# Squares of an input tile on ScalarE: two tiles ahead instead of three, over 15 channel chunks instead of 16

**Trace summary.** The page is one execution under the profiler, slowest core; times in us unless marked ns, Lnnn a source line. Parts: engine busy times, 40 slices in busy tenths (PEclk is TensorE's granted clock), DMA queues, the critical chain, the costliest instruction groups (busy, mean ns, idle before and its releaser), DMA issues.

```text
span 3230.9 us, 59195 instructions; the slowest of 8 cores (3225.6 to 3230.9 us)
## 1 busy us (share of the span) xinstructions
PE 3164.9 (98%) x20825; PEld 1535.3 (48%) x20825; DVE 1753.7 (54%) x2308; ACT 1708.1 (53%) x1988; POOL 142.7 (4%) x197
## 2 busy tenths in 40 slices
PE   6988999999999999999999999999999989999999
PEld 4776744444444444444444444444444434444444
DVE  2777511247677767766776776776777771000100
ACT  2444300057877777777777778778778770000000
POOL 2000000000000000000000000000000000000000
PEclk9999999999999999999999999999999999999999
DMA  9554653421220220230221212212203165766651
GB/s 154 102 98 92 118 86 71 67 21 16 32 24 13 32 27 13 24 35 13 24 29 19 24 19 29 24 16 32 24 13 32 28 157 111 144 139 146 145 124 59
DMA packets 165818, 191.97 MB, mean 59 GB/s; under 512 B 105504, under 2 KB 126240, under 8 KB 156832
## 3 DMA queue, kind: packets, MB, share of 16 engines
q0 software_dynamic: 133264, 130.17, 28.8%
q1 hardware_dynamic: 32272, 58.02, 5.9%
HBM read 285.29 MB, written 24.64 MB: 96 GB/s over the span
## 4 chain that ended last, share of the span: by engine, by line
PE 90%; ACT 3%; DVE 2%; issue 2%; DMA 2%; POOL 0%; DVEq 0%; another core or an unknown queue 0%; ACTq 0%; SPq 0%; POOLq 0%
PE sps L923 14%; PE sps L1106 14%; PE avps L951 14%; PE fps L862 9%; PE sps L934 8%; PE fps L1027 8%; PE fps L984 7%; PE fps L996 5%; PE sps L1114 3%; PE fps L1008 3%; ACT sqx L688 2%; DMA w_kva_bf<-w_kva 1%; DVE X L486 1%; PE sps L796 1%; PE sps L795 1%
## 5 line engine op out<-in xcount | busy, mean ns | idle before, releaser
L779 ACT ACTIVATE PT<-sps,grow 128x1024 bf16<-128x1024 f32 x1024 | 1097.9, 1111 | 444.9 <-PE sps L934 314.2
L554 DVE TENSOR_TENSOR acc<-acc,PT 128x1024 f32<-128x1024 f32 x896 | 1096.8, 1224 | 433.2 <-ACT PT L779 410.6
L951 PE MATMUL avps<-PT,V1h 128*128 128x512 bf16 x2048 | 606.2, 379 | 0.3 <-ACT PT L779 0.3
L923 PE MATMUL sps<-qnopeT,knopeT 128*128 128x512 bf16 x2048 | 544.3, 378 | 11.2 <-ACT PT L779 11.1
L1027 PEld LDWEIGHTS fps<-wkvb,k_cnT 128*128 128x128 bf16 x4096 | 250.4, 98 | 163.9 <-issue 105.2
L923 PEld LDWEIGHTS sps<-qnopeT,knopeT 128*128 128x128 bf16 x2048 | 186.4, 97 | 284.1 <-issue 100.0
L658 DVE TENSOR_TENSOR stage<-sps,xres 128x512 f32<-128x512 f32 x64 | 44.3, 692 | 498.3 <-PE sps L1114 275.6
L1027 PE MATMUL fps<-wkvb,k_cnT 128*128 128x128 bf16 x4096 | 313.0, 220 | 0.0
L934 PE MATMUL sps<-qropeM,ropeP 64*128 64x512 bf16 x2048 | 310.0, 381 | 0.9 <-DMA qropeM<-qrot 0.9
L862 PE MATMUL fps<-X,wcol 128*128 128x512 bf16 x1280 | 280.5, 379 | 0.0
L984 PE MATMUL fps<-k_cnT,wkvb 128*128 128x512 bf16 x1024 | 263.3, 380 | 0.1
(11 more groups left out here) (150 smaller groups left out, 2779.0 us busy)
## 6 DMA issues: line engine op xcount, KB each, us to landing
X<-xb POOLq DMA_DIRECT2D x29, 1024.0 KB, 9.4
wo<-w_o POOLq DMA_DIRECT2D x7, 4096.0 KB, 30.6
wcol<-wcols POOLq DMA_DIRECT2D x20, 1024.0 KB, 9.0
xres<-x SPq DMA_DIRECT2D x64, 256.0 KB, 3.7
out<-stage SPq DMA_DIRECT2D x64, 256.0 KB, 3.2
wqn<-w_qb POOLq DMA_DIRECT2D x32, 384.0 KB, 8.9
wkvb<-w_kvb POOLq DMA_DIRECT2D x32, 256.0 KB, 7.3
qropeM<-qrot SPq DMA_DIRECT2D x64, 128.0 KB, 2.3
```

Source lines behind the costliest of these rows:

```text
L554: e.tensor_tensor(a[:], a[:], PT[g % 4][:], ALU.add).then_inc(v_add, 1)
L779: e.activation(PT[g % 4][:], s_ps[g % 2][:], AF.Exp, scale=SCALE, bias=grow[:, h % 2:h % 2 + 1]).then_inc(s_exp, 1)
L923: e.matmul(s_ps[gg % 2][:, v * 512:v * 512 + 512], knopeT[h % 2][:, k:k + 128], qnopeT[h % 2][:, q], start=True, stop=False)
L951: i = e.matmul(av_ps[qc][:], V1h[h % 2][:, k:k + 128], PT[g % 4][:, u * 512:u * 512 + 512], start=(p == 0 and u == 0), stop=(p == 15 and u ...
```

**Old kernel.**

| what | value |
|---|---|
| time, median of 3 runs | 3233.58 us (3232.66 to 3234.53) |
| profiled execution, its own time | 3232.48 us |
| its span | 3230.9 us |
| TensorE busy | 3164.9 us (98%) |
| VectorE busy | 1753.7 us (54%) |
| ScalarE busy | 1708.1 us (53%) |
| 200 to 280 us: TensorE, VectorE, ScalarE busy | 71.78, 63.23, 36.02 us of 80 |
| 200 to 280 us: granted clock of TensorE | 0.96 |
| 330 to 340 us: TensorE busy, granted clock | 10.00 us of 10, 1.00 |

**Task.**

```python
def _layernorm(x, axis=-1, eps=1e-5):
    m = jnp.mean(x, axis=axis, keepdims=True)
    v = jnp.var(x, axis=axis, keepdims=True)
    return (x - m) / jnp.sqrt(v + eps)
...
q_c = rmsnorm(hidden_states @ w_qa, g_qa)
q = (q_c @ w_qb).reshape(b, s, NH, QK).transpose(0, 2, 1, 3)
kv = hidden_states @ w_kva
k_c, k_rope = (kv[..., :KVR], kv[..., KVR:])
k_c = rmsnorm(k_c, g_kva)
kst = (k_c @ w_kvb).reshape(b, s, NH, ND + VD).transpose(0, 2, 1, 3)
k_nope, v = (kst[..., :ND], kst[..., ND:])
...
scores = jnp.einsum('bhqd,bhkd->bhqk', query, key_s) * scaling
attn = jax.nn.softmax(scores, axis=-1)
out = jnp.einsum('bhqk,bhkd->bhqd', attn, v)
out = out.transpose(0, 2, 1, 3).reshape(b, s, NH * VD)
return out @ w_o
...
xn = _layernorm(x, axis=-1)
x = x + attn_ref(xn, ...) + ffn_ref(xn, U, S, V)
```

**Patch.** SC goes from 16 to 15. So `sqx` holds 15 values of 4 bytes for each token, ScalarE's neighbouring writes (which go by tokens) are 60 bytes apart instead of 64, each tile has 1,920 squares for a partition instead of 2,048, and TensorE multiplies 17 chunks of a tile by themselves instead of 16. The squares of tile it + 2, not it + 3, are made and added up in turn it; turn 0 makes none, since the first three tiles are done ahead of the loop.

```diff
-SC = 16
+SC = 15
...
                 chain(it)
-                if it + NP0 < TSB:
-                    square_sums(it + NP0)
+                if 1 <= it < TSB - 2:
+                    square_sums(it + 2)
...
-                    for k in range(SC * XP // DC):
+                    for k in range(math.ceil(SC * XP / DC)):
                         e.wait_ge(d_x0[k], 16 * NP0)
...
-                if it + NP0 < TSB:
-                    squares(it + NP0)
+                if 1 <= it < TSB - 2:
+                    squares(it + 2)
```

**Forecast.** A loop of waits through ScalarE and VectorE bounds the first stage, not TensorE, until both meet near 9.40 us a tile. 25.8 us gained less 0.9 led to likeliest 3210 us, 8 in 10 between 3205 and 3229.

**Outcome.** The edit saved 0.55% of the run time.

| what | before | after |
|---|---|---|
| time, median | 3233.59 us (3232.66 to 3234.53, 4 runs) | 3216.81 us (3215.05 to 3219.38, 4 runs) |
| ratio to before | | 0.9945, 95% interval 0.9932 to 0.9958 |
| profiled execution, its own time | 3232.48 us | 3215.71 us |
| its span | 3230.9 us | 3214.2 us |
| 200 to 280 us: TensorE busy | 71.78 of 80 us | 74.36 of 80 us |

The kernel became 16.8 us faster, 0.52% by the two medians (the ratio in the table puts it at 0.55%); 23.6 us were forecast.

A forecast was written before the change was run, and what follows sets the result against it.

The forecast's parts named there:

- the stage and its limit: First stage, 155 to 322 us: TensorE waits for a loop through ScalarE and VectorE; 15 tiles lose 26.6 us.
- writes 60 bytes apart at the dense rate: ScalarE's squares in the first stage: 1,920 values take about 2.1 us, where 2,048 took 3.68 us.
- the sum: Forecast's total for the first stage: 25.8 us gained over 15 tiles, less 0.05 for each of 17 others, 0.9.
- VectorE's whole wait of 1.59 us: VectorE's idle time before each sum of squares in the first stage: claimed to go, all 1.59 us a tile.
- what two tiles ahead is worth: Squares in the first stage: two tiles ahead are enough, since they then need a landed tile; no gain given.
- with the rate unchanged: First-stage case where only the count of squares falls: 0.37 us a tile saved, some 5 us in all, 3229.
- the arithmetic, had the premise held: First stage, with writes 60 bytes apart at the dense rate: 15 x (11.12 - 9.40) = 25.8 us gained.
- the cost on TensorE: First stage: one more product of a chunk with itself, 0.05 us a tile, making TensorE's own pace 9.40.

**Why the forecast was right in its direction and too large.**

**The main cause.** The kernel got faster mainly because squares made two tiles ahead instead of three no longer wait for a tile that is still landing. With that part alone it took 3222.8 us, 9.6 us less than before. Before, the squares of tile 11, the first that streams, were due in the turn of tile 8, while its load had just been issued. ScalarE stood still 6.44 us and VectorE 8.08 us. So the loop of squares on ScalarE and, on VectorE, their sum, the small operations for mean and variance and the centring of a resident tile, which is slower than TensorE through tiles 8 to 23 (21.9 us for two tiles against 18.7), started later and never caught up. With two tiles ahead alone its first centring came 8.6 us earlier: 6.5 us by this wait, and 2.1 us were there before, since a wait of 2.28 us for a load in turn 0 had gone as well. In a kernel that kept turns 0 to 7 as before, made none in turn 8 and went two tiles ahead from turn 9 on, the gain was 9.7 us all the same. How the 9.6 us of time divide between the two waits isn't shown. The second part is the smaller count of squares: with 15 chunks alone the kernel took 3226.4 us, 6.0 us less, most of it because two tiles of that loop take 21.3 us and not 21.9, seven times over.

**Right: the stage and its limit.** The forecast said that between 155 and 322 us TensorE waits for that loop, that 26.6 us are lost there over fifteen tiles, and that what is gained goes through to the end. These fifteen tiles went from 166.8 to 152.9 us, which is 13.9 of the 16.8 us gained, and 2.0 us more were there when they began.

**Wrong: writes 60 bytes apart at the dense rate.** This step of the sum failed. ScalarE writes its squares a step of 60 bytes apart where it was 64, and the forecast took the rate of a write without a step for them. It put the squares at about 2.1 us and so took VectorE's whole wait of 1.59 us off each tile. They took 3.51 us, 1.83 ns a value against 1.80 before, and the wait only fell to 1.42 us. The dense rate itself was guessed fairly well: written one behind the other, the same squares took 1.81 us. It was the belief that a step of 60 bytes earns it that nothing in the trace bore out, since the rows given were one write with a step of 64 bytes and one without a step. The Trainium skill, SBUF — State Buffer, section "Door 1: The DMA port swizzle", says that SBUF is accessed in lines of 16 bytes and that each access that goes on to a new line costs extra. By that rule each write pays at steps of 60 and 64 bytes, and only every fourth f32 value in a dense write goes on to a new line; the three durations, 3508, 3681 and 1805 ns, agree in direction. No run here tried a step within 16 bytes.

**Missed: what two tiles ahead is worth.** The forecast only said that two tiles ahead are enough, and gave it no price; with the rate unchanged it expected 3229 us, 12 us above what was measured. The rate was unchanged. So it is partly luck that 3216.8 us lie between the 3205 and 3229 that were forecast: the gain came mainly from a part that the forecast didn't price. The sign was in the very row of the squares: 11.3 us of idle time ahead of them, all of it waiting for the loads of tiles, at 5 of 32. Of these, 2.28 us stood in turn 0 and 6.44 us just ahead of the stretch in which that loop is the limit.

**Right: the arithmetic, had the premise held.** With the writes dense and the sums left at 2.15 us (they then add up neighbouring values and not those of one token) the kernel took 3202.2 and 3202.7 us, TensorE was busy for 80.00 of 80 us, and a tile took the 9.40 us that were forecast. The fifteen tiles took 141.0 us, 25.8 less than before, just as summed up. It came out 7.5 us below the forecast of 3210 us for other reasons: these tiles began 3.8 us earlier, where the sum took 0.9 us off for the others; the sum itself gives 3208.7; and the kernel before took over 1 us less beside this run. For the change as it is, the fifteen tiles gained 11.9 us less than the sum, and the tiles ahead of them 2.0 us that it didn't have, so the two partly cancelled.

**Right: the cost on TensorE.** The forecast put the added product at 0.05 us a tile. It is seen in the pace, 9.40 us a tile against 9.35 where TensorE is the limit.

**Left open.** Some 1 us of the 16.8 isn't accounted for by the loads of tiles. In the profiled core of the kernel before, TensorE waited once in the later stages for a DMA (`qropeM`), 0.9 us, and in that of the changed kernel not; whether that is the rest isn't shown. Why the 15 chunks alone gave 6.0 us and not the 4 that were expected was followed only to the centrings, the first 0.9 and the last 5.2 us earlier.

**What to carry to other kernels.**

When a producer works ahead of its consumer, look at what its input waits for. One tile too far ahead, it asks for a buffer that has only just been given back, and the wait can land on an engine that has no time to lose. Price a strided access only from a row with that stride, not from a dense one, and check whether the engine that gets dense access merely hands the stride to the next (squares 3.51 to 1.81 us, sums 2.15 to 3.45 us). An operation's idle time by releaser is worth reading even when its sum is small: 8.7 of the 11.3 us in one row stood ahead of the stretch in which that engine's loop is the limit, and two tiles ahead alone, which took them away, gained 9.6 us.

**What was not expected of the hardware.**

ScalarE's squares, written in f32 with a step of 60 bytes, were as slow as with 64 (1.83 and 1.80 ns a value), and about twice as fast without a step (1805 ns for 1,920 values, 0.94 ns each). VectorE's sum over 15 values 512 bytes apart takes 3446 ns where neighbouring ones take 2153 ns, 1.6 times as long.
